# A graph network layer: ScalarE gives the reciprocal root in place of the root at every normalisation

**Trace summary.** One profiled execution on the slowest core, in us unless ns is written; L12 is line 12 of the kernel. 1 busy time (PEld: TensorE's weight loads), 2 busy tenths in 40 slices (PEclk: granted clock), 3 DMA queues, 4 the chain that ended last, 5 costly groups with the idle time before them and its releaser, 6 DMA issues.

```text
span 2107.5 us, 40815 instructions
## 1 busy us (share of the span) xinstructions
PE 1704.4 (81%) x7110; PEld 1175.7 (56%) x7111; DVE 903.3 (43%) x3968; ACT 409.1 (19%) x1209; POOL 1570.0 (74%) x1637
## 2 busy tenths in 40 slices
PE   0079989888787999849888798888888978888887
PEld 0057756556565666536566566555555655555555
DVE  8965434434344443414434344434343434333435
ACT  6841111111111111101111111111111111111112
POOL 7776777777777777777777777777777777777773
PEclk9999989999899899969999899999999999998999
DMA  9995656555565565656556555555555555555552
GB/s 386 344 226 148 163 155 167 164 159 164 156 167 154 162 167 159 155 147 170 157 162 167 158 166 157 161 157 166 160 161 158 160 157 163 159 153 154 166 168 77
DMA packets 372192, 358.43 MB, mean 170 GB/s; under 512 B 258336, under 2 KB 315744, under 8 KB 371968
## 3 DMA queue, kind: packets, MB, share of 16 engines
q0 software_dynamic: 78192, 213.62, 35.1%
q1 hardware_dynamic: 237184, 90.49, 16.8%
q10 hardware_dynamic: 56592, 51.54, 7.6%
HBM read 328.99 MB, written 26.48 MB: 169 GB/s over the span
## 4 chain that ended last, share of the span: by engine, by line
SPq 34%; POOL 26%; issue 17%; PE 13%; DMA 5%; DVE 2%; ACT 2%; DVEq 0%; ACTq 0%; POOLq 0%
POOL ring L478 26%; SPq L430 24%; SPq L426 6%; PE acc_banks L709 4%; DMA ring<-h_table,src_all 3%; SPq L364 2%; PE agg_bank L553 2%; PE agg_bank L563 1%; PE y_bank L541 1%; PE z_bank L541 1%; ACT ring L854 1%; PE agg_bank L566 1%; DMA ring<-x 1%; PE agg_bank L564 1%; PE acc_banks L717 1%
## 5 line engine op out<-in xcount | busy, mean ns | idle before, releaser
L478 POOL DMA_INDIRECT ring<-h_table,src_all x1541 | 1477.8, 959 | 480.0 <-issue 462.4
L709 PE MATMUL acc_banks<-ring,onehot 128*128 128x320 f32 x3274 | 983.1, 452 | 195.2 <-DMA ring<-h_table,src_all 117.0
L709 PEld LDWEIGHTS acc_banks<-ring,onehot 128*128 128x128 f32 x3274 | 623.9, 197 | 515.7 <-issue 306.0
L1273 DVE TENSOR_SCALAR onehot<-iota,dst_rel 128x128 f32<-128x128 f32 x1664 | 351.7, 298 | 240.2 <-PE acc_banks L709 219.6
L929 DVE SCALAR_TENSOR_TENSOR visit_rows<-agg_bank,h_in 128x256 f32<-128x256 f32 x98 | 41.6, 425 | 825.9 <-PE agg_bank L566 818.8
L771 ACT ACTIVATE uT<-z_bank,fp 128x128 f32<-128x128 f32 x196 | 79.1, 453 | 1121.4 <-PE z_bank L547 1121.4
L553 PE MATMUL agg_bank<-wm,ST 128*128 128x256 f32 (+1 forms) x582 | 174.0, 422 | 0.0
L553 PEld LDWEIGHTS agg_bank<-wm,ST 128*128 128x128 f32 (+1 forms) x582 | 110.7, 203 | 59.7 <-issue 40.0
L777 ACT ACTIVATE r_bank<-y_bank,fp 128x128 f32<-128x128 f32 x196 | 58.7, 338 | 423.7 <-PE y_bank L541 423.5
L547 PE MATMUL z_bank<-ident,z 128*128 128x128 f32 x196 | 41.2, 295 | 92.8 <-DMA ring<-h_table 91.7
L563 PE MATMUL agg_bank<-wl,u 128*128 128x256 f32 x388 | 115.3, 422 | 0.0
(11 more groups left out here) (180 smaller groups left out, 1196.3 us busy)
## 6 DMA issues: line engine op xcount, KB each, us to landing
ring<-h_table SPq DMA_DIRECT2D x4096, 1.0 KB
ring<-edges SPq DMA_DIRECT2D x205, 256.0 KB
ring<-h_table,src_all POOLq DMA_INDIRECT x1541
h_in<-h_table ACTq DMA_DIRECT2D x98, 128.0 KB
visit_rows<-h_table ACTq DMA_DIRECT2D x98, 128.0 KB
visit_rows<-x ACTq DMA_DIRECT2D x98, 128.0 KB
out<-o ACTq DMA_DIRECT2D x93, 128.0 KB
xs<-x SPq DMA_DIRECT2D x10, 896.0 KB, 13.8
```

The lines of the kernel that those rows point to most:

```text
L478: nc.gpsimd.indirect_dma_start(out=ring[:, k * G + j, 0:D], out_offset=None, in_=rows, in_offset=bass.IndirectOffsetOnAxis(ap=src_all[:, g ...
L709: return nc.tensor.matmul(acc_of(at), onehot[:, hot + j, :], rhs[:, slot * G + j, :], start=False, stop=True, skip_group_check=True)
L1273: op = nc.vector.tensor_scalar(onehot[:, ((k + AHEAD) % OG) * G + j, :], iota[:, :], dst_rel[:, bass.ds((g + AHEAD) * G + j, 1)], None, AL ...
```

**Old kernel.**

| of the profiled execution | |
|---|---|
| its time, its span | 2108.86 us, 2107.5 us |
| mean granted TensorE clock | 0.935 |
| busy: PE, GpSimd, VectorE, ScalarE | 1704.4, 1570.0, 903.3, 409.1 us |
| chain that ended last: SyncE queue, GpSimd, issue, PE | 34%, 26%, 17%, 13% |
| the same: DMA, VectorE, ScalarE | 5%, 2%, 2% |
| window 25 to 50 us: VectorE, ScalarE busy, DMA share | 22.80, 24.16 us, 1.02 |
| window 50 to 75 us: VectorE, ScalarE busy, DMA share | 22.80, 23.90 us, 0.97 |
| window 75 to 100 us: VectorE, ScalarE busy, DMA share | 22.10, 20.54 us, 1.02 |
| one visit: z written, and taken up by TensorE | 1005.85 us, 1011.45 us |

**Task.**

```python
h = relu(layernorm(x, eps=1e-5))                      # x: 12500 x 256
messages = concat([h[src], edge_attr], -1) @ W_message  # 212500 edges, sorted by dst
agg = segment_sum(messages, dst)
v = relu(agg) + h
u = layernorm(v, eps=1e-6) * aggr_scale + aggr_bias
u = u + relu(u @ W0 + b0)
u = u + relu(u @ W1 + b1)
u = u + (u @ W2 + b2)
out = x + layernorm(h + u, eps=1e-6) * out_scale + out_bias
```

**Modification.** ScalarE's activation gives 1/sqrt(|var + eps|) and writes it where VectorE's reciprocal wrote. VectorE's sum var + eps and its reciprocal go. The first product of the Newton step, formerly y * (var + eps), becomes one instruction (var + eps) * y; the other two instructions of the step stay. Declarations and names of semaphores, which change with it, are left out here.

```diff
@@ -784,7 +780,7 @@
 
         def act_visit(act, n, sel, load_at, late_at, store):
             act.wait_ge(moments_ready, n + 1)
-            nc.scalar.activation(std[:, :], mv[:, :, 1], ACT.Sqrt, bias=eps[:, 0:1]).then_inc(std_ready, 1)
+            nc.scalar.activation(ry[:, :], mv[:, :, 1], ACT.Abs_reciprocal_sqrt, bias=eps[:, 0:1]).then_inc(root_ready, 1)
             act.dma_start(h_in[:, :], h_blocks[:, bass.ds(load_at, 1), :].rearrange("p b d -> p (b d)")).then_inc(h_in_in, 16)
             act.dma_start(h_late[:, :], h_blocks[:, bass.ds(late_at, 1), :].rearrange("p b d -> p (b d)")).then_inc(late_in, 16)
             act.dma_start(x_late[:, :], x_blocks[:, bass.ds(late_at, 1), :].rearrange("p b d -> p (b d)")).then_inc(late_in, 16)
@@ -803,11 +799,11 @@
         def act_end(act, sel, store):
             def roots(count, first, n):
                 act.wait_ge(end_moments, count)
-                nc.scalar.activation(std_end[:, first:first + n], mv_end[:, first:first + n, 1], ACT.Sqrt,
-                                     bias=eps[:, 0:1]).then_inc(end_std, 1)
+                nc.scalar.activation(ry_end[:, first:first + n], mv_end[:, first:first + n, 1], ACT.Abs_reciprocal_sqrt,
+                                     bias=eps[:, 0:1]).then_inc(end_root, 1)
 
             act.wait_ge(moments_ready, NB)
-            nc.scalar.activation(std[:, :], mv[:, :, 1], ACT.Sqrt, bias=eps[:, 0:1]).then_inc(std_ready, 1)
+            nc.scalar.activation(ry[:, :], mv[:, :, 1], ACT.Abs_reciprocal_sqrt, bias=eps[:, 0:1]).then_inc(root_ready, 1)
             act.wait_ge(block_closed, NB)
             nc.scalar.activation(S_cur[:, :], acc_of(sel), ACT.Copy).then_inc(block_saved, 1)
             act.wait_ge(st_done, NB)
@@ -839,12 +835,12 @@
 
         @block.scalar
         def _(act):
-            nc.scalar.preload_act_table(ACT.Sqrt)
+            nc.scalar.preload_act_table(ACT.Abs_reciprocal_sqrt)
             def x_root(u):
                 wide = XB if UNITS[u][0] == "chunk" else G
                 act.wait_ge(x_moments_ready, u + 1)
-                nc.scalar.activation(x_std[:, u % 2, 0:wide], x_mv[:, u % 2, 0:wide, 1], ACT.Sqrt,
-                                     bias=x_eps[:, 0:1]).then_inc(x_std_ready, 1)
+                nc.scalar.activation(x_y[:, u % 2, 0:wide], x_mv[:, u % 2, 0:wide, 1], ACT.Abs_reciprocal_sqrt,
+                                     bias=x_eps[:, 0:1]).then_inc(x_root_ready, 1)
 
             def x_to_h(u):
                 kind, n = UNITS[u]
@@ -943,17 +939,14 @@
             dve.wait_ge(u2_ready, n + 1)
             nc.vector.tensor_tensor(u1[:, :], uT[:, :], r[0], ALU.add)
             dve.wait_ge(moments_ready, n + 1)
-            nc.vector.tensor_scalar(var[:, :], mv[:, :, 1], EPS, None, ALU.add)
             step(nc.vector.scalar_tensor_tensor(scaled[:, :], back, mv[:, 1, 0:1], rows[:, 0:D], ALU.subtract, ALU.mult))
-            dve.wait_ge(std_ready, n + 1)
-            step(nc.vector.reciprocal(ry[:, :], std[:, :]))
+            dve.wait_ge(root_ready, n + 1)
+            step(nc.vector.scalar_tensor_tensor(rt[:, :], mv[:, :, 1], EPS, ry[:, :], ALU.add, ALU.mult))
             stepped(6)
-            step(nc.vector.tensor_tensor(rt[:, :], ry[:, :], var[:, :], ALU.mult))
+            step(nc.vector.scalar_tensor_tensor(ru[:, :], rt[:, :], -0.5, ry[:, :], ALU.mult, ALU.mult))
             stepped(7)
-            step(nc.vector.scalar_tensor_tensor(ru[:, :], rt[:, :], -0.5, ry[:, :], ALU.mult, ALU.mult))
-            stepped(8)
-            nc.vector.scalar_tensor_tensor(rstd[:, :], ru[:, :], 1.5, ry[:, :], ALU.add, ALU.mult).then_inc(rstd_ready, 1)
-            dve.wait_ge(rstd_ready, n + 1)
+            nc.vector.scalar_tensor_tensor(rstd[:, :], ru[:, :], 1.5, ry[:, :], ALU.add, ALU.mult).then_inc(rroot_ready, 1)
+            dve.wait_ge(rroot_ready, n + 1)
             nc.vector.tensor_scalar(z[:, :], v[:, :], mv[:, 0, 0:1], rstd[:, 0:1], ALU.subtract, ALU.mult).then_inc(z_ready, 1)
             dve.wait_ge(out_stored, n * 16 + 16)
             nc.vector.scalar_tensor_tensor(o[:, :], scaled[:, :], rstd[:, 1:2], xb[:, :], ALU.mult, ALU.add).then_inc(out_ready, 1)
@@ -979,13 +972,10 @@
             def roots(count, first, n, between=()):
                 js = slice(first, first + n)
                 dve.wait_ge(end_moments, count)
-                step(nc.vector.tensor_scalar(var_end[:, js], mv_end[:, js, 1], EPS, None, ALU.add))
-                dve.wait_ge(end_std, count)
-                inverse_at = step(nc.vector.reciprocal(ry_end[:, js], std_end[:, js]))
                 for j, b in between:
                     scale(j, b)
-                need(inverse_at)
-                need(step(nc.vector.tensor_tensor(rt_end[:, js], ry_end[:, js], var_end[:, js], ALU.mult)))
+                dve.wait_ge(end_root, count)
+                need(step(nc.vector.scalar_tensor_tensor(rt_end[:, js], mv_end[:, js, 1], EPS, ry_end[:, js], ALU.add, ALU.mult)))
                 need(step(nc.vector.scalar_tensor_tensor(ru_end[:, js], rt_end[:, js], -0.5, ry_end[:, js], ALU.mult, ALU.mult)))
                 need(step(nc.vector.scalar_tensor_tensor(rstd_end[:, js], ru_end[:, js], 1.5, ry_end[:, js], ALU.add, ALU.mult)))
 
@@ -1097,22 +1087,18 @@
             def x_scale(u, k):
                 s, wide = u % 2, slice(0, XB if UNITS[u][0] == "chunk" else G)
                 if k == 0:
-                    dve.wait_ge(x_moments_ready, u + 1)
-                    nc.vector.tensor_scalar(x_var[:, wide], x_mv[:, s, wide, 1], EPS_IN, None, ALU.add)
-                    dve.wait_ge(x_std_ready, u + 1)
-                    nc.vector.reciprocal(x_y[:, wide], x_std[:, s, wide]).then_inc(x_step, 1)
+                    dve.wait_ge(x_root_ready, u + 1)
+                    nc.vector.scalar_tensor_tensor(x_t[:, wide], x_mv[:, s, wide, 1], EPS_IN, x_y[:, s, wide],
+                                                   ALU.add, ALU.mult).then_inc(x_step, 1)
                 elif k == 1:
-                    dve.wait_ge(x_step, u * 4 + 1)
-                    nc.vector.tensor_tensor(x_t[:, wide], x_y[:, wide], x_var[:, wide], ALU.mult).then_inc(x_step, 1)
+                    dve.wait_ge(x_step, u * 3 + 1)
+                    nc.vector.scalar_tensor_tensor(x_u[:, wide], x_t[:, wide], -0.5, x_y[:, s, wide], ALU.mult, ALU.mult).then_inc(x_step, 1)
                 elif k == 2:
-                    dve.wait_ge(x_step, u * 4 + 2)
-                    nc.vector.scalar_tensor_tensor(x_u[:, wide], x_t[:, wide], -0.5, x_y[:, wide], ALU.mult, ALU.mult).then_inc(x_step, 1)
+                    dve.wait_ge(x_step, u * 3 + 2)
+                    nc.vector.scalar_tensor_tensor(x_rstd[:, s, wide], x_u[:, wide], 1.5, x_y[:, s, wide],
+                                                   ALU.add, ALU.mult).then_inc(x_step, 1)
                 elif k == 3:
-                    dve.wait_ge(x_step, u * 4 + 3)
-                    nc.vector.scalar_tensor_tensor(x_rstd[:, s, wide], x_u[:, wide], 1.5, x_y[:, wide],
-                                                   ALU.add, ALU.mult).then_inc(x_step, 1)
-                elif k == 4:
-                    dve.wait_ge(x_step, u * 4 + 4)
+                    dve.wait_ge(x_step, u * 3 + 3)
                     nc.vector.scalar_tensor_tensor(x_shift[:, s, wide], x_mv[:, s, wide, 0], -1.0, x_rstd[:, s, wide],
                                                    ALU.mult, ALU.mult).then_inc(x_norm_ready, 1)
 
@@ -1135,7 +1121,7 @@
                 if u >= 2:
                     dve.wait_ge(x_moments_ready, u - 1)
                 done = u == 0 or u - 1 in EAGER
-                left = [] if done else list(range(5))
+                left = [] if done else list(range(4))
                 for k in range(count):
                     rows_at = staged(n)[:, k, :] if kind == "chunk" else raw_tile(n, k)[:, 0:D]
                     op = nc.vector.bn_stats(x_stats[:, u % 2, k, :], rows_at)
@@ -1150,7 +1136,7 @@
 
             def x_finish(u):
                 x_aggregate(u)
-                for k in range(5):
+                for k in range(4):
                     x_scale(u, k)
 
             def cast_iotas():
```

More of the change, by code:

```diff
@@ L128, in build @@
         stats_end, mv_end = few[:, :, 0:6], few[:, :, 6:8]
-        var_end, std_end, ry_end, rt_end, ru_end, rstd_end = (few[:, :, 8 + k] for k in range(6))
+        ry_end, rt_end, ru_end, rstd_end = (few[:, :, 8 + k] for k in range(4))
         onehot = sb("onehot", [P, OG * G, P])
@@ L197, in build @@
         x_mv = sb("x_mv", [P, 2, WIDE, 2])
-        x_var = sb("x_var", [P, WIDE])
-        x_std = sb("x_std", [P, 2, WIDE])
-        x_y = sb("x_y", [P, WIDE])
+        x_y = sb("x_y", [P, 2, WIDE])
         x_t = sb("x_t", [P, WIDE])
@@ L229, in build @@
         mv = sb("mv", [P, 2, 2])
-        var = sb("var", [P, 2])
-        std = sb("std", [P, 2])
         ry = sb("ry", [P, 2])
@@ L273, in build @@
         x_moments_ready = sem("x_moments_ready")
```

(10 more changed lines are left out.)

**Effect.** The kernel needs nearly the same time, 0.12% less.

Over 29 runs of each kernel the changed one takes 2100.74 us (2097.72 to 2109.55) and the one before 2103.28 us (2100.85 to 2109.1). The ratio is 0.9988 with a 95% interval of 0.9982 to 0.9993: 1.5 to 3.8 us faster, 2.5 us by the medians. The execution that was profiled is a long one, 2111.57 us with a span of 2110.1 us, so its stages are of use and its total is not.

What follows compares the result with a forecast made beforehand. The prediction took GpSimd's one-after-another issue of gathers to bound most of the run. From 2104.3 us it took 1.0 us for the start-up and 0.3 us for the end, giving 2103.0 us, range 2099.5 to 2105.0 us.

Steps and rivals of the forecast that it cites:

- the likeliest case: Whole kernel: time within 0.2% of the kernel before, chance 0.80; faster by over 0.2% 0.13, slower 0.07.
- the two terms of the forecast: Start-up gain of 1.0 us, carried through to the end, and end gain of 0.34 us, entered as 0.3 us.
- GpSimd's gathers bind the middle: Most of the run: 1541 gathers of 959 ns and 480.0 us between them, 1957.8 of 2107.5 us, untouched by the change.
- The visits are worth nothing: 98 block visits: z comes about 0.3 us earlier, but TensorE takes it up some 5 us later, so no gain.
- The end is 0.34 us shorter: Two roots on the end's chain: a 0.18 us reciprocal goes, and in the last a sum and reciprocal, 0.08 us each.
- The merged first step: Newton step: the merged first instruction costs what the product cost, so it adds no gain or loss.
- The start-up gives 1.0 us of the 8.9 us: Start-up: VectorE loses 8.9 us of work; 1.0 us gain moves the first h table gather and carries to the end.
- A second table for the new function: Start-up rival: two more table loads of 1283 ns in each of 24 units, 62 us, kernel about 2165 us.

**Why the prediction was right, and where it missed.**

**The outcome.** The kernel became 2.5 us faster (0.9988, interval 0.9982 to 0.9993), within 0.2% as the likeliest case had it; the time of 2100.74 us lies in the range of 2099.5 to 2105.0 us, and the forecast was 2103.0 us. Of the 2.3 us between them 1.0 us is the kernel before, whose median over 29 runs is 2103.28 and not 2104.27 us. The rest is the gain itself, forecast at 1.3 us and measured at 2.5 us. That the time came so near is in part luck: of the two terms of the forecast one took a path that the traces don't show.

**The main cause** is that VectorE no longer does the sum and the reciprocal at each normalisation: with both put back everywhere under the new function the kernel took 2112.84 us against 2109.63 us of the changed one and 2111.86 us of the kernel before on the same chip (ratios 1.0007, 0.9991, 1). The ends of the two intervals overlap (0.9996 to 1.0018, 0.9982 to 0.9999), but the interval of the 29 runs, 0.9982 to 0.9993, lies below the first. Where the two instructions count is shown for 0.36 us at the end and, less firmly, for about 1 us in the start-up. The remaining 1 us or so is not located: it is less than one execution differs from the next.

**GpSimd's gathers bind the middle: right.** Its 1541 gathers take 961 ns each where they took 959, with 483.5 us between them (480.0). After the seventy-second no gather waits over 0.33 us, in either kernel or in the nine further traces. So the change can't reach the middle by a wait, but only by the length of the gathers.

**The visits are worth nothing: right as to the wait, not settled as to the time.** The argument was that z is written some 5 us before TensorE takes it up. In the kernel before it is 3.3 us or more in 97 of the 98 visits. The first visit is the exception: there TensorE takes z up 0.05 us after it is written, and only a load that ends later keeps z off the path. With four sums and reciprocals in every visit the kernel stayed at 0.9988, the changed kernel's ratio, which is the argument's strongest support, as in its first visit z had already become the last thing that TensorE waited for. With one of each put back in the visits alone it was at 0.9999 (0.9990 to 1.0007), which speaks for up to 1.7 us. With twelve of each it lost 6.7 us, where a cost in proportion to one of 1.7 us would be 20 us; its trace lost 6.8 us up to the end of the first visit, where z was last too and TensorE's clock was low. What is left open is the gathers' own length: where most gathers took 946 ns, the middle was 2.1 us longer with the two instructions back in the visits (two traces against four), and where it took 949 ns it was not.

**The end is 0.34 us shorter: right.** From the reciprocal's 0.18 us and the two 0.08 us on the chain. Measured 0.36 us, from 23.19 to 22.83 us, over ten traces, and 0.26 us between the traces of the two kernels alone (23.08 and 22.82 us). It comes where it was read: no reciprocal between root and Newton step, and the last scalings run while ScalarE takes the root. The merged first step costs what the product cost, as was said: 0.09 us in the last root of both.

**The start-up gives 1.0 us of the 8.9 us: near in size, by a path that was wrong.** ScalarE and the DMA engines were full, and VectorE's wait for the root grew from 10.3 to 12.6 us in place of a part of the work. With the two instructions put back in the start-up alone the kernel took 2109.18 us, with four of each 2111.67 us: 0.8 us for each further one. But the gain was said to move the first gather from the h table and to carry through from there. GpSimd didn't wait for the table in either kernel. The gather came 1.8 us earlier (119.14 against 120.96 us) because the 88 gathers ahead of it took 89.5 in place of 91.4 us, and then GpSimd only waited longer at the seventeenth, 6.28 us against 3.18 us, for TensorE to finish the first visit. The path goes by VectorE's first visit, which came 2.2 us earlier, a load that ScalarE's queue issues behind its root, and TensorE. On it 2.04 us of lead were lost to a load that took 1.54 us longer and to matmuls at a granted clock of 0.83 in place of 1.00, in the trace of the changed kernel. From the seventeenth gather to the sixty-fourth it is 66.00 us in all eleven traces, so what arrives there does carry. It came to 1.2 us there, as the mean of four traces with the two instructions in the start-up less that of five without, with a scatter of 1 to 4 us.

**A second table for the new function: did not happen.** It would have cost 62 us in the start-up. The trace has one table load of 1283 ns, and the function takes 292 ns as the root did. The Trainium skill, "ScalarE: Activation LUTs", section "Table sets: the hidden batching unit", says that relu, copy and identity are in every set; the trace agrees, with a single load for 1209 instructions of ScalarE.

**What to carry to other kernels.**

Instructions taken off an engine are worth what the last wait behind them gives back: of 8.9 us of VectorE's work in a stretch where ScalarE and the DMA engines are full about 1 us seems to have come through, while 0.36 us on the straight chain of the end came back whole. Before a lead is carried from one engine to the next, look whether the next one was waiting: GpSimd was not waiting for the table, so an earlier table could give it nothing. Then follow the lead to the next place where two paths meet: in the trace of the changed kernel VectorE's first visit came 2.2 us earlier than in the one before, and the gather that hangs on it 1.1 us later. An effect of 0.1% needs many runs, and traces of several variants compared stage by stage, since one trace against one can point the wrong way.

**What the runs showed of the hardware.**

The same middle of 1331 gathers, from the 201st from the h table to the tenth from the last, takes 1673.8 to 1685.1 us in eleven executions of nearly the same program, and no gather in it waits over 0.33 us. The executions fall in two kinds by the most common length of a gather. In six it is 946 ns, and the middle takes 1673.8 to 1677.2 us; in four it is 949 ns, and the middle takes 1681.3 to 1685.1 us; in one both occur (1680.2 us). The same program can do either: the changed kernel had 949 ns in one trace and 946 ns in another. By themselves 3 ns in 1331 gathers are 4.0 us of the 7.6 us between the means of the two kinds. What sets the length is open.

The rest is in gathers that run beside VectorE. In the traces before and after, those that overlap none of VectorE's instructions take 948 ns (753 and 778 of them); those that overlap the building of one-hot matrices alone take 985 ns before and 987 ns after; those that overlap only other instructions, most of them a visit's, take 950 ns before and 955 ns after, and of the latter one gather of 3.40 us makes 6 ns (395 gathers). Those that overlap both take 1012 and 1035 ns. So it is beside the one-hot builds that gathers grow, and hardly beside the instructions of a visit alone. The Trainium skill, "GPSIMD Engine Reference", section "Specifications", says that GpSimd's interface to SBUF is shared with VectorE and that some kinds of VectorE's instructions contend for it. The one-hot builds agree with it, at 37 ns per gather (985 against 948 ns).

A single gather near the end can take 3.4 to 4.2 us. Five of the eleven traces have one, always the 1533rd, 1534th or 1535th of 1541, as here in the changed kernel (timeline, start us, us), without a wait before it:

```profile
2070.42 0.95 POOL L474 DMA_INDIRECT ring<-h_table,src_all  x1 [0.30 <-issue]
2071.67 3.40 POOL L474 DMA_INDIRECT ring<-h_table,src_all  x1 [0.30 <-issue]
```

And a visit at TensorE's lower clock costs more than the whole change gives. The chain of the kernel with twelve sums and reciprocals in each visit, in its first visit (start us, us), where the granted clock was 0.59 from 136 to 152 us:

```profile
139.27 2.86 PE agg_bank L551 x6
142.13 2.00 PE agg_bank L561 x4
144.13 1.15 PE agg_bank L562 x2
145.28 1.15 PE agg_bank L564 x2
146.43 1.71 PE y_bank L539 x8
148.14 1.43 PE z_bank L539 x8
```

These groups sum to 10.3 us. In the visit near the end of the kernel before the same six, from 2070.56 to 2076.15 us on its chain, take 5.6 us.
